# Four small reorderings in a two-layer transformer kernel: turn of og, row maxima, copies of v, weight turns

## What was changed

In attention0, turn_og(i-1) moves from behind slot_weights(i) to behind values(i), the wait of turn_es for ogT_s goes one step further back, ScalarE copies ogT_s after the square instead of before esT_s, and v_s of step 0 is copied before the first exponentials. In mlp0, the maxima of w2 move behind the first pair, those of w1 are spread over three pairs instead of four, and one row of w1 is rounded one step sooner. In attention1, weight turns 3 and 4 use other banks, turn 3 comes behind scores(0), project_v(1) behind scores(1), and v is copied for each group by itself. Two warming matmuls are added.

```diff
-WARM_FIRST, WARM_HS, WARM_OG, WARM_Y = 15, 2, 6, 1
+WARM_FIRST, WARM_HS, WARM_OG, WARM_Y = 15, 2, 6, 3
...
         def norm(i):
             pool.wait_ge(o_eps, i + 1)
+            pool.wait_ge(o_norm, i)
...
         def turn_es(i):
             pe.wait_ge(s_exp, i + 1)
-            if i >= 2:
-                pe.wait_ge(ogT_ev, i - 1)
+            if i >= 3:
+                pe.wait_ge(ogT_ev, i - 2)
...
         def turn_og(i):
-            pe.wait_ge(esT_ev, i + 2)
+            pe.wait_ge(esT_ev, min(i + 3, STEPS))
             pe.wait_ge(o_norm, i + 1)
...
             slot_weights(i)
-            if i == LAST:
-                heads_out(i - 2, (2, HQ))
-                values(i)
-            if i >= 1:
-                turn_og(i - 1)
-            if 2 <= i < LAST:
+            if i >= 2:
                 heads_out(i - 2, (2, HQ))
             if one:
                 turn_es(i + 1)
                 scores(i + 1)
-                values(i)
+            values(i)
+            if i >= 1:
+                turn_og(i - 1)
...
             if now:
                 pT_out(i)
-            if i >= 1:
-                ogT_out(i - 1)
             if one:
                 esT_out(i + 1)
             if now:
                 if i < LAST:
                     w_high(LEAD + i, 1)
                 square(i)
+                if i >= 1:
+                    ogT_out(i - 1)
                 if ATT_SLICES <= MLP_FROM + i < SLICES:
                     w_high(MLP_FROM + i, 0)
+            if not now:
+                v_out(0)
             if one:
                 exps(i + 1)
             if two:
                 s_e(i + 2)
-            if one:
+            if now and one:
                 v_out(i + 1)
...
-    ROW_JOBS = [[], row_jobs[0:1], row_jobs[1:2], [], row_jobs[2:6], row_jobs[6:8], row_jobs[8:10], row_jobs[10:]]
+    ROW_JOBS = [[], row_jobs[0:1], row_jobs[1:2], [], row_jobs[2:6], row_jobs[6:8], row_jobs[8:11], row_jobs[11:]]
...
-            if k < A_PAIRS:
-                done = row_max(0, slice(k * R1 // A_PAIRS, (k + 1) * R1 // A_PAIRS))
+            if 1 <= k < A_PAIRS:
+                done = row_max(0, slice((k - 1) * R1 // (A_PAIRS - 1), k * R1 // (A_PAIRS - 1)))
...
-        row_scales(1, row_max(1, slice(0, R2)))
         for k in range(A_PAIRS):
             pair(k)
             if k == 0:
+                row_scales(1, row_max(1, slice(0, R2)))
                 scales()
                 ternary(0)
...
-    FILLS = [4, 5, 6, 7, 3, 0, 4, 5, 6]
+    FILLS = [4, 5, 6, 2, 1, 0, 4, 5, 6]
...
         def project_v(g):
+            pe.wait_ge(v_ev, g)
...
         def values(g):
             pe.wait_ge(e_tr, g + 1)
+            pe.wait_ge(v_ev, g + 1)
+            pe.wait_ge(w_low, 4 + g)
...
         project_qk(1)
-        turn_w(3)
         turn_qk(0)
         project_v(0)
-        pe.wait_ge(w_low, 4)
+        pe.wait_ge(w_low, 3)
         pe.wait_ge(sw2_ev, 1)
         mask(0)
         scores(0)
-        project_v(1)
+        turn_w(3)
         turn_qk(1)
-        pe.wait_ge(v_ev, 1)
-        turn_w(4)
         mask(1)
         scores(1)
+        project_v(1)
+        turn_w(4)
         turn_w(5)
         values(0)
...
         w1_high(2)
+        qk_out(0)
         w1_high(3)
-        qk_out(0)
         qk_out(1)
...
-        def v_out():
-            dve.wait_ge(v_mm, G)
-            dve.tensor_tensor(v[:, :, :, 0:HD], V.rearrange("p (g h d) -> p g h d", g=G, d=HD),
-                              heads(bqkv[:, 2 * D:3 * D]).unsqueeze(1).to_broadcast([P, G, NH, HD]), ALU.add).then_inc(v_ev, 1)
+        def v_out(g):
+            dve.wait_ge(v_mm, g + 1)
+            dve.tensor_tensor(v[:, g, :, 0:HD], heads(V[:, g * D:(g + 1) * D]), heads(bqkv[:, 2 * D:3 * D]), ALU.add).then_inc(v_ev, 1)
...
         w1_low(2)
+        v_out(0)
+        soft(0)
         w1_low(3)
-        soft(0)
-        v_out()
         turn_e(0)
         soft(1)
+        v_out(1)
         w1_low(4)
```

## The program it belongs to

```python
x = x + L0_attn(L0_cond(x, id_a))      # per-batch 32x32 mixing; 16 heads, slot attention (64 slots), rope, RMS norm, silu gate
x = x + L0_ffn(L0_cond2(x, id_b))      # gated MLP with LoRA adapters; gated FFN with ternary weights w1, w3, w2
x = x + L1_attn(L1_cond(x, id_c))      # LoRA adapter; causal attention, 16 heads of 16
x = x + L1_ffn(L1_cond2(x, id_d))      # expert matrix per batch; gated FFN, weights and activations rounded to 8 bits

# in L0_attn, per head
ok = enz * (mask(q k^T) @ es);  qv = softmax(ok)
W2 = mask((qv * enz) @ es^T);   o = W2 @ v
o_g = o * rsqrt(mean(o*o) + EPS) * g_norm * silu(g);  out = o_g @ Wo.T
# in L1_ffn, per weight row
scale = max(|w|) / 127;  q = clip(round(w / scale), -127, 127) * scale
```

## Baseline

| | |
|---|---|
| time, median of 3 runs | 240.07 us (226.29 to 240.59) |
| the profiled execution | 224.27 us |
| its span | 222.5 us (the cores: 216.3 to 222.5 us) |
| TensorE matmul busy | 196.1 us, 88% |
| VectorE busy | 145.8 us, 66% |
| GpSimd busy | 106.8 us, 48% |
| ScalarE busy | 92.8 us, 42% |
| chain that ended last | TensorE 54%, VectorE 14%, GpSimd 7%, issue 7%, ScalarE 4% |

### Profiler output for the unedited kernel

How to read it: one execution, slowest core, us unless ns; L and a number is a source line. 1 busy time by engine, 2 the same in 40 slices (tenths; PEclk the granted TensorE clock), 3 DMA queues, 4 the chain that set the end, 5 groups by cost and what they waited for, 6 DMA issues and landing times.

```text
span 222.5 us, 5307 instructions; the slowest of 8 cores (216.3 to 222.5 us)
## 1 busy us (share of the span) xinstructions
PE 196.1 (88%) x2184; PEld 158.7 (71%) x2184; DVE 145.8 (66%) x271; ACT 92.8 (42%) x188; POOL 106.8 (48%) x104
## 2 busy tenths in 40 slices
PE   7497959998999999969699899999897998689983
PEld 2377638686796879757588689999796757577742
DVE  0148886775778869696937547798848436543494
ACT  2144242535447191838264433332267222421551
POOL 3206882867757677792928570585334800000000
PEclk9999996999999999999979999999999999967999
DMA  5289999999051401350000039597000000000001
GB/s 114 101 189 296 318 333 340 326 317 356 12 191 18 175 0 46 146 202 0 0 3 3 1 75 315 168 345 223 0 0 0 4 0 3 3 6 3 0 0 47
DMA packets 6327, 26.02 MB, mean 117 GB/s; under 512 B 752, under 2 KB 2752, under 8 KB 4512
## 3 DMA queue, kind: packets, MB, share of 16 engines
q1 hardware_dynamic: 5312, 23.19, 31.9%
q0 software_dynamic: 704, 2.13, 3.0%
q10 hardware_dynamic: 288, 0.37, 1.1%
HBM read 25.42 MB, written 0.26 MB: 115 GB/s over the span
## 4 chain that ended last, share of the span: by engine, by line
PE 54%; DVE 14%; POOL 7%; issue 7%; ACT 4%; DVEq 0%; POOLq 0%; ACTq 0%
PE banks L1030 11%; PE banks L425 6%; PE banks L437 6%; PE banks L531 5%; PE banks L475 3%; PE banks L561 2%; POOL w_lo L319 2%; PE banks L118 2%; PE banks L1420 2%; PE banks L1463 2%; PE banks L498 2%; POOL es_lo L336 2%; PE banks L1477 1%; DVE enz L793 1%; PE banks L1452 1%
## 5 line engine op out<-in xcount | busy, mean ns | idle before, releaser
L319 POOL TENSOR_TENSOR w_lo<-w_lo_raw,w_hi 128x1024 fp32r<-128x1024 f32 x11 | 26.8, 2442 | 1.0 <-DVE og L831 0.9
L642 ACT ACTIVATE w_hi<-w_lo_raw 128x1024 fp32r<-128x1024 f32 x18 | 18.9, 1051 | 8.8 <-DMA w_lo_raw<-in_w_slices 8.8
L531 PE MATMUL banks<-ogT_s,wo 128*128 128x128 f32 x128 | 17.7, 287 | 1.0 <-ACT ogT_s L634 0.8
L531 PEld LDWEIGHTS banks<-ogT_s,wo 128*128 128x128 f32 x128 | 16.2, 200 | 1.7 <-ACT ogT_s L634 1.6
L1013 POOL DMA_INDIRECT we_own<-in_we,expert_rows x8 | 10.8, 1347 | 10.7 <-DMA w1r<-in_w1i 8.8
L330 POOL TENSOR_TENSOR turned<-turn_x1c,turn_x2s 128x512 f32<-128x512 f32 x7 | 9.1, 1303 | 13.1 <-DVE turn_x2s L770 13.0
L437 PE MATMUL banks<-w_lo_raw,hs_f 128*128 128x512 f32 x32 | 15.3, 598 | 0.0
L793 DVE RECIPROCAL enz<-banks 128x128 f32<-128x128 f32 x16 | 15.0, 943 | 0.0
L425 PE MATMUL banks<-hs_f,w_lo_raw 128*128 128x256 f32 x64 | 15.0, 379 | 0.0
L1714 POOL TENSOR_TENSOR row<-row 128x1 f32<-128x1 f32 x2 | 0.4, 190 | 29.1 <-DVE row L1839 29.1
L118 PE MATMUL banks<-zeros 128*128 128x512 bf16 x44 | 12.9, 426 | 1.3 <-POOL zeros L304 1.3
(11 more groups left out here) (268 smaller groups left out, 599.5 us busy)
## 6 DMA issues: line engine op xcount, KB each, us to landing
w_lo_raw<-in_w_slices SPq DMA_DIRECT2D x12, 1024.0 KB, 11.1
tern_raw<-in_w SPq DMA_DIRECT2D x3, 768.0 KB, 13.0
wo<-in_wo SPq DMA_DIRECT2D x1, 2048.0 KB, 26.0
wo<-in_att_w SPq DMA_DIRECT2D x1, 1536.0 KB
w1r<-in_w1i SPq DMA_DIRECT2D x1, 1408.0 KB, 9.4
w_lo_raw<-in_w_slices SPq DMA_DIRECT2D x2, 512.0 KB, 6.7
w2r<-in_w2i SPq DMA_DIRECT2D x1, 704.0 KB, 5.2
v_s<-in_ws2b SPq DMA_DIRECT2D x1, 384.0 KB, 8.1
```

Of the source, the lines that this page charges most:

```text
L319: pool.tensor_tensor(low_part(n, 1), raw(n, 1), high(n, 1).bitcast(F32), ALU.subtract).then_inc(w_low_b, 1)
L531: x = pe.matmul(YS[:, at:at + P], m.wo[:, i // G * HQ + h, c * P:(c + 1) * P], ogT_s[:, i % 2, h * P:(h + 1) * P], start=False, stop=(i == ...
L642: act.activation(high(n, half), raw(n, half), ACT.Copy).then_inc(w_first, 1)
```

## Expected

TensorE was taken to bound the kernel, so only its waits could be won: 2.3 + 0.5 + 1.0 - 0.3 - 0.3 + 0.3 = 3.5 us (1.5%). Forecast 223 us against the shortest timed 226.29 us, range 219 to 239 us.

## Measured

The edit saved 2.6% of the run time.

| | kernel before | changed kernel |
|---|---|---|
| median of all runs | 227.13 us (224.61 to 240.59, 10 runs) | 221.76 us (218.42 to 235.91, 10 runs) |
| ratio | 1 | 0.974 (0.968 to 0.980) |
| profiled execution | 224.27 us | 221.61 us |
| its span (all cores) | 222.5 us (216.3 to 222.5) | 219.8 us (214.9 to 219.8) |

Without them the changed kernel's runs lie near 220.5 us and those of before near 226.3 us: 5.8 us, where 3.5 us had been forecast.

A forecast was written before the change was run, and what follows sets the result against it.

The forecast's parts named there:

- TensorE bounds the kernel, only its waits can be won: Whole kernel: TensorE is busy 88% of the profiled span, so only waits can be won; the change removes almost no work.
- The turn of og moved later: First attention loop: og waits (2.6 us) and ogT_s wait (0.9 us) vanish, some return at exz, es_lo; 2.3 of 3.5 us.
- The early v_s: First attention: a 2.1 us wait goes, but es_lo's matmul hangs on the same exponentials; ScalarE frees 0.49 us earlier: 0.5 us.
- The FFN rows: FFN: row maxima leave the first pair, where TensorE never waits, and lengthen the last one; 0.3 us lost.
- The second attention: Second attention: scores(0) needs one w_lo less, v is copied in halves around the softmax, turn_qk(1) comes forward; about 1.0 us.
- Two more warming matmuls: Behind the last turn: two added warming matmuls cost about 0.3 us.
- one row job sooner: On ScalarE: one row job taken sooner gives 0.3 us back.
- The feared outcome: First attention: later turn holds og, GpSimd slips about 0.6 us in each of 8 steps; kernel ends at 228 to 231 us.

## Review

### Why the direction was right and the size was not

The cause of the 2.6% is that TensorE's waits shrank in three stages, and that the stretches at half clock behind such waits became fewer or shorter. In the first attention this is shown: with the waits filled, the clock stayed. In the FFN stage the clock fell, between 130 and 150 us, on 10 of the 11 profiled cores where TensorE waited 1.79 us or more in the first pair, and on none of the 69 others. In the second attention it is only inferred that the lower clock follows from the waits. The length of a stage in TensorE's trace prices each part better than the time of the slowest core does. Ten executions were profiled: the kernel before, the changed kernel twice, and seven kernels that have some of the parts in the old order and some in the new one. Means over all their cores:

| stage | old order | new order |
|---|---|---|
| loop of the first attention | 89.0 us (24 cores) | 87.4 us (48 cores) |
| FFN stage, adapter MLP to the first matmul on zT | 32.3 us (32 cores) | 31.6 us (48 cores) |
| the gap ahead of the first turn of w1r | 0.4 us (32 cores) | 0.1 us (48 cores) |
| second attention | 28.0 us (40 cores) | 26.9 us (40 cores) |

(The loop leaves out the kernel whose waits were filled with matmuls on zeros.) That is 1.6, 0.7, 0.3 and 1.1 us, 3.7 us in all, and the earlier v_s adds 0.2 us on the mean core: 3.9 of the 4.3 us by which the mean core of the changed kernel was shorter on one chip (219.4 to 215.1 us). The forecast of 3.5 us for the slowest core fell 2.3 us short of the 5.8 us measured; what it lacked is the FFN rows, taken for a loss, and the clock, which was in none of its terms.

On the slowest core, the metric, the parts weigh differently, and there they are less certain. With the FFN rows alone put back the kernel took 221.5 instead of 219.3 us on the same chip (ratios to the kernel before 0.983 and 0.9735), 2.1 us or about 1.0%, but from two runs and with overlapping intervals. With the attention loop alone put back it took 222.2 us (ratio 0.9795 against 0.974 for the whole change), about 0.5%, or 1.2 us. The second attention put back gave 0.9797, the same size but with an interval from 0.958 to 1.001. The earlier v_s is worth 0.4 us (0.9753 against 0.9735). The four add up to about 2.3%. The single differences are no larger than their intervals, so the order of the parts on the slowest core is not shown. A reason why the FFN rows weigh more there than on the mean core would be that they lengthen the stage on some cores only: its longest core took 34.0 to 34.6 us in each of the four executions with the old rows, 31.6 to 32.5 us in the six with the new ones.

- **"TensorE bounds the kernel, only its waits can be won": held.** Its busy time went from 196.1 to 197.3 us while the kernel fell by 2.6%.
- **The turn of og moved later, 2.3 us: the wait for og went as forecast, the size was too high.** The wait of 2.6 us for og went; waits of scores for the masked weights grew from 0.3 to 2.0 us, since turn_og had covered VectorE's masking. This return had been named in kind (a wait for the next stage) but laid on exz and es_lo, and by the waits alone nearly 1 us would be left. The rest of what the loop gained is the clock, which the forecast left out. The loop went from 89.2 to 87.5 us, and the new loop alone in the kernel before gave 0.9 us (ratio 0.996, interval 0.991 to 1.001).
- **The early v_s, 0.5 us because the matmul on es_lo hangs on the same exponentials: held.** The wait of 2.1 us became one of 1.8 us for es_lo, and the late copy put back cost 0.4 us (0.2 us on the mean core).
- **The FFN rows, a loss of 0.3 us since "the first pair is where TensorE never waits": this step failed.** It was read from the slowest core of one execution, where TensorE did follow without a gap. Core 1 of that same execution waited 1.8 us there and core 2 waited 1.2 us, because VectorE's row maxima waited up to 2.6 us for the load of w2 and up to 2.5 us for that of w1, ahead of and inside the first pair. With the old rows in the otherwise changed kernel these TensorE waits were 2.0 to 2.4 us on five of eight cores and the granted clock read 0.91 in 130 to 150 us on the same five. The term was a gain, not a loss: 0.7 us on the mean core, and 2.1 us on the slowest in two runs. How much it is worth hangs on when the loads land. In the one profiled execution of the kernel before the stage took 30.6 to 34.0 us over the cores and 31.6 us in the mean, as long as after the change (31.5 to 31.7 us, mean 31.6), so there the new rows gained nothing on the mean core; with the old rows in the changed kernel it took 31.1 to 34.6 us, mean 33.4. The longer last pair did cost something: its wait grew from 0.6 to 0.8 us.
- **The second attention, 1.0 us by a chain that needs one w_lo less and splits v: the size came out, the mechanism only in small part, so the size is partly luck.** TensorE's wait for w_lo shrank from 0.7 to 0.5 us and the gaps ahead of the product with v from 2.3 to 1.4 us on the slowest core. Yet over the cores whose clock stayed full in 178 to 202 us the stage takes 26.6 us with the old order (8 cores) and 26.3 us with the new one (21 cores), 0.3 us less. The larger part is the clock: it read 0.87 or less on 20 of 40 cores with the old order and 0.93 or more on all 40 with the new one. Which of the moves in that stage does this is not shown, as they were only put back together.
- **Two more warming matmuls 0.3 us lost, one row job sooner 0.3 us won.** From the last turn to the last matmul on Wo it is 2.44 instead of 2.40 us, so nearly nothing lost; the gap ahead of the first turn of w1r fell from 0.4 to 0.1 us in the mean of all profiled cores, 0.3 us won.
- **Left out altogether: the granted clock.** Behind the two og waits it fell from 2.4 to 1.2 GHz for a while on six of eight cores (0.91 to 0.94 in 93 to 113 us), which made the step behind it 1.3 us longer (12.4 instead of 11.1 us). Five matmuls on zeros put into each of those waits kept it at 1.00 on all eight cores with nothing else changed. The loop then took 88.4 instead of 89.2 us, median, and 87.9 us on the four cores whose clock had no other drop in it. The Trainium skill, "TensorE: Matmul & The Clock Gate", section "HAM oscillation — how this bites in real kernels", tells of a kernel whose matmuls start at the low clock behind every wait for a DMA, waits of about 3 to 5 us. This case's traces agree in part: with the old rows in the changed kernel the clock fell behind waits of 2.0 to 2.4 us for VectorE, itself held up by two loads, and did not fall on the core that waited 1.2 us. Here shorter waits than in that kernel were enough, and only some of them. Over the core spans of all runs that count on one chip, a kernel's mean core is 4.3 us shorter with the change (219.4 to 215.1), at a mean clock of 0.989 instead of 0.973. An estimate, from the slope of span against clock over the cores of the kernels run on that chip (about 190 us for one whole unit of clock): 0.016 x 190 = 3.0 us of the 4.3 go with the clock and 1.3 us with the rest. That is a correlation, and only the filled waits test the clock by itself. They show that the drop goes with the idle time, but in that kernel the second attention took 28.6 instead of 27.1 us, and no gain of the whole is shown (ratio 1.002, interval 0.995 to 1.010).

The feared outcome, GpSimd and og held up by the later turn for 0.6 us a step, didn't come: the last two full steps of the loop shortened from 11.8 and 11.0 to 10.7 and 10.5 us (medians over the cores).

Open: why the low clock in the second attention got longer when the one in the loop was taken away. The three kernels with the old second attention and no drop in the loop (new loop alone, waits for og filled, second attention put back) have 6 of 24 cores at 0.79 in 178 to 202 us; the two with a drop in the loop have none of 16. No run isolates it.

### What to carry to other kernels

Read a wait on every core before calling a place free of waits: behind a DMA the slowest core of one execution may be the one that doesn't wait, and the metric is the slowest core of each execution anew. Keep work that reads a late load out of the middle of a chain that TensorE waits for, even when the work itself is short (1.6 and 0.7 us here). When TensorE is nearly always busy, count a wait of 1 to 2 us as more than itself, as its matmuls behind it may run at half clock; removing one such place may gain little while others remain (here the new loop alone gave 0.4%, the whole change 2.6%). And when single parts differ by less than their intervals, compare the length of their stage over all cores and all profiled kernels: 24 to 48 cores on each side priced here what the run times could not.

### What the hardware showed that was not expected

- Two waits of 1.3 us in a stretch where TensorE is otherwise busy were enough for the granted clock to fall on 5 or 6 of 8 cores (0.91 to 0.94 in 93 to 113 us) in the three profiled kernels that had them; in the seven executions that lacked or filled them all 56 cores read 1.00 there.
- Of 80 profiled cores, 11 had a TensorE wait of 1.79 to 2.36 us in the first pair of the FFN stage. The clock read 0.91 in 130 to 150 us on 10 of them and 1.00 on all the others.
- The same loads landed so differently on the cores of one execution that the wait behind w2 ran from none to 2.6 us.
- The slowest core may follow a saving in one place badly: the new loop alone made the mean core 1.9 us faster and the slowest 0.9 us (ratio 0.996, interval 0.991 to 1.001).
- The second attention ran at 0.87 or less of the clock on 20 of 40 cores in one order of its work and on none of 40 in the other, though at full clock the two orders differ by 0.3 us.
